# A second PSUM bank for ten of the experts' second products, and a new order of the steps with tile 0 normalized first

## The chip, the cores and the metric

The kernel runs on all eight NeuronCores of one Trainium2 chip, one batch element of 512 tokens on each; the cores exchange nothing. The metric is the device time of the slowest core, in microseconds (us). A core has a tensor engine (TensorE, PE in the rows; its weight loads are PEld), a vector engine (VectorE, DVE), a scalar engine (ScalarE, ACT), GpSimd (POOL), and a queue for transfers (SyncE, SP). Each engine takes its instructions in the order in which the program lists them; engines wait for each other by semaphores.

## The reference

Per core, X is 512 tokens by 128 channels, and four layers are added to it:

```
x = x + attention(layernorm(x))   # 16 heads of 8, window of 64, rotary embedding, projection
x = x + ffn(layernorm(x))         # 8 experts, the best 2 weighed by softmax; silu(x W1) * (x W2), then W3
x = x + scan(layernorm(x))        # selective scan: 128 channels x 16 states, delta, B, C from x
x = x + ffn(layernorm(x))         # the same experts again
```

Every expert is computed for every token and weighed (most weights are zero). All is float32; the experts' products are made of float16 pairs, high and low part, in three matmuls.

## The kernel before

X stays in SBUF as four tiles of 128 tokens. Attention goes by tile, the experts and the scan by half (two tiles, 256 tokens). There are four expert blocks b, 0 and 1 for the first expert layer (half 0, half 1), 2 and 3 for the second, and eight experts in each, so the steps `up:n` and `down:n` run over n = 8b + e from 0 to 31. The scan has 16 steps `decay:k`, `drive:k`, `state:k`, eight for each half.

The order of the work is one list written out by hand, SCHEDULE, of items `step:index`. Each engine walks the whole list and issues its own part of an item, if it has one, so moving an item moves it on each engine that has a part in it. The steps that matter here:

- `xn:t` centres and scales tile t (`center` on VectorE, L347 to L350), transposes it on TensorE (L808) and copies it out on ScalarE (L652); `qkv:t` multiplies (L818 to L820); `rope:t` and `stack:t` turn and stack queries and keys on VectorE (L364 to L375) and GpSimd (L606, L609). `stat:k` takes the statistics of tile 1 (k = 1) and of tiles 2 and 3 (k = 2) on VectorE (L339, L342) and the power on GpSimd (L599, L601); the statistics of tile 0 stand ahead of the list. `stat:1` waits for the transfer of tile 1, `qkv:0` and the transpose for the one of the first constants (k_first).
- `tr:t`, `m:k`, `red:k`, `neg:t`, `q2:t`, `p:k`, `e:k`, `v:k`, `yc:t`, `y:t`, `yt:t`, `out:t` are the rest of attention: transposed stacks, scores for the maximum, the maximum on VectorE (L388), the scores again, the exponential on ScalarE (L670), the sum over the values, the projection.
- `wh:k` makes high halves of the weights on ScalarE, `wl:k` the low halves, k = 0 to 2 on VectorE (L429) and the others on GpSimd (L615); `wd:0` and `casts:0` prepare constants of the scan.
- `up:n` makes both first products (L939 to L941) in banks 0 and 1, silu on ScalarE (L707) and the product on VectorE (L475). `split:n` makes the high half on ScalarE (L714) and the low half on GpSimd (L582; for n = 31 on VectorE, L482). `down:n` makes the second product on TensorE (L979, L981, and with the low half L987) and adds it to X on VectorE (`collect`, L493).
- `route:b` picks the experts and `gates:b` weighs them, on VectorE (L76 to L94), with a tanh on ScalarE between them (L699).

All second products use one bank, psY = bank 4, so `down:n` waits on TensorE until the product of n-1 has been added (`y_used`). Bank 5 holds the transposed stacks of attention (psD) and later the decays (psE); banks 2 and 3 hold the probabilities' scores and later the drives (psX). Before the list, TensorE runs 11 matmuls on zeros (L786).

Of the kernel before, what the change touches and what calls it, by code (L numbers as in the profile page):

```python
# [86 lines left out]
def weigh_experts(dve, chained, M, b):  # L87
# [9 lines left out]
SCHEDULE = """  # L97
stat:1 xn:0 stat:2 qkv:0 xn:1 rope:0 qkv:1 va:0 stack:0 tr:0 va:1 xn:2 rope:1 wh:0 va:2 stack:1 m:0 qkv:2 red:0 m:1
xn:3 rope:2 red:1 neg:0 tr:1 qkv:3 stack:2 e:0 q2:0 wh:1 m:2 red:2 p:0 rope:3 vz:0 tr:2 m:3 v:0 e:1 p:1 wh:2 wh:3 e:2
red:3 neg:1 m:4 stack:3 q2:1 wl:0 yc:0 v:1 red:4 p:2 tr:3 y:0 p:3 m:5 e:3 yt:0 wl:1 v:2 red:5 yc:1 v:3 neg:2 m:6 wl:2  # L100
wl:3 wl:4 q2:2 red:6 va:3 y:1 p:4 out:0 wh:4 wh:5 wh:6 wl:5 red:7 m:7 e:4 wl:6 yt:1 e:5 neg:3 p:5 out:1 norm:0 q2:3
v:4 p:6 e:6 norm:1 norm:2 v:5 yc:2 wl:7 casts:0 wd:0 enter:0 p:7 y:2 route:0 e:7 up:0 gates:0 v:6 yc:3 wl:8 wh:7 wh:8
v:7 yt:2 up:1 split:0 split:1 wl:9 y:3 out:2 up:2 down:0 wh:9 yt:3 up:3 split:2 wh:10 down:1 up:4 wl:10 out:3 norm:3
down:2 split:3 up:5 wh:11 norm:4 norm:5 split:4 split:5 down:3 up:6 enter:1 wl:11 down:4 up:7 down:5 split:6 split:7
up:8 route:1 gates:1 up:9 down:6 split:8 up:10 down:7 norm:6 split:9 split:10 up:11 down:8 norm:7 norm:8 up:12 down:9
split:11 split:12 scan_in:0 up:13 down:10 delta_1:0 down:11 delta_2:0 up:14 parts:0 split:13 down:12 inputs_B:0 up:15
decay:0 drive:0 drive:1 split:14 state:0 down:13 decay:1 state:1 inputs_C:0 drive:2 decay:2 down:14 split:15 drive:3
decay:3 state:2 state:3 down:15 gather:0 norm:9 drive:4 drive:5 norm:10 norm:11 state:4 state:5 decay:4 decay:5
scan_in:1 gather:1 delta_1:1 drive:6 decay:6 drive:7 delta_2:1 inputs_C:1 gather:2 parts:1 fill:0 fill:1 state:6
state:7 decay:7 decay:8 inputs_B:1 drive:8 drive:9 decay:9 state:8 state:9 gather:3 scan_sum:0 decay:10 scan_out:0  # L110
decay:11 norm:12 norm:13 drive:10 drive:11 norm:14 state:10 decay:12 state:11 gather:4 decay:13 enter:2 decay:14
drive:12 drive:13 decay:15 state:12 state:13 up:16 drive:14 route:2 gather:5 up:17 drive:15 split:16 gates:2 up:18
down:16 split:17 split:18 state:14 up:19 down:17 split:19 state:15 up:20 down:18 gather:6 split:20 up:21 gather:7
scan_sum:1 down:19 split:21 scan_out:1 norm:15 norm:16 up:22 norm:17 down:20 up:23 split:22 enter:3 down:21 up:24
split:23 split:24 down:22 up:25 route:3 down:23 gates:3 up:26 down:24 split:25 up:27 down:25 split:26 split:27 up:28
down:26 up:29 split:28 down:27 up:30 down:28 split:29 split:30 up:31 down:29 split:31 down:30 down:31
"""
# [4 lines left out]
                                      "inputs_C", "scan_out")]  # L122
LOW_ON_VECTOR = (0, 1, 2)
SPLIT_ON_VECTOR = (BLOCKS * E - 1,)
STATS = ((0,), (1,), (2, 3))


def layers(nc, sb, psum, sem, X, K, W, M, x_in, x_out, dram, groups, loaded):
# [185 lines left out]
    with nc.Block() as block:  # L314

        @block.vector
        def _(dve):
# [167 lines left out]
            def collect(n):  # L485
# [296 lines left out]
        def _(pe):  # L782
# [183 lines left out]
            def down(n):  # L966
# [56 lines left out]
            def decay(k):  # L1023
# [200 lines left out]
```

## Time and profile before

| | us |
|---|---|
| median of 3 runs (lowest to highest) | 162.07 (161.38 to 162.21) |
| the profiled execution | 161.57 |
| span of its slowest core (core 4) | 159.8 |
| spans of cores 0 to 7 | 159.5, 155.8, 159.0, 155.9, 159.8, 155.8, 159.5, 157.9 |

The span runs from the first to the last instruction of a core; 1.77 us of the profiled execution lie outside it. Busy time on core 4, as a share of the span: TensorE 86%, VectorE 78%, ScalarE 58%, GpSimd 51%. In rows of the timeline the first number is the start, the second the duration, both in us; a bracket at the end gives the engine's idle time just before, and what ended it. The granted clock is a share of TensorE's full clock.

### The profile page before, as it was taken

What the parts mean: (1) busy time and instruction counts of PE and PEld (TensorE: products, weight loads), DVE (VectorE), ACT (ScalarE), POOL (GpSimd) and SP (SyncE); (2) the same over time, 40 slices, a digit from 0 to 9 for tenths busy, and PEclk for the clock granted to TensorE, in tenths of its full rate; (3) what the DMA queues carried; (4) which work ended last, traced back from release to release, by engine and by line L of the source; (5) the groups of instructions that cost most, each with busy time, mean ns of one, the idle gap of its engine ahead of it and who ended that gap; (6) DMA issues with size and microseconds to landing.
All of it is one profiled execution on the core that took longest, in us unless ns stands there. A gap on an engine that the chain in (4) does not pass through costs nothing.

```text
span 159.8 us, 4412 instructions; the slowest of 8 cores (155.8 to 159.8 us)
## 1 busy us (share of the span) xinstructions
PE 137.2 (86%) x1673; PEld 100.8 (63%) x1673; DVE 124.7 (78%) x334; ACT 93.2 (58%) x189; POOL 81.2 (51%) x92
## 2 busy tenths in 40 slices
PE   6567999979999999989987779397889999999972
PEld 2154665554578987879775445245467867889861
DVE  4376798899667695786789999989999968776672
ACT  3014139994599977456897436445765554545540
POOL 3453123244208979477134966068456985446350
PEclk9955699999999999999999999959999999999998
DMA  5999700000000000000000000000000000000001
GB/s 46 288 279 299 279 6 0 4 4 4 0 6 0 4 2 0 4 2 0 4 0 0 4 0 0 0 6 0 2 0 0 4 0 4 0 0 33 6 0 33
DMA packets 2116, 5.29 MB, mean 33 GB/s; under 512 B 240, under 2 KB 1328, under 8 KB 1712
## 3 DMA queue, kind: packets, MB, share of 16 engines
q1 hardware_dynamic: 1952, 4.96, 10.6%
q8 instruction: 13, 0.21, 0.6%
q10 hardware_dynamic: 144, 0.07, 0.1%
q14 instruction: 7, 0.06, 0.1%
HBM read 4.76 MB, written 0.26 MB: 31 GB/s over the span
## 4 chain that ended last, share of the span: by engine, by line
PE 54%; DVE 18%; ACT 12%; issue 7%; POOL 3%; DMA 3%; SPq 1%; DVEq 0%; ACTq 0%; POOLq 0%
PE bank L939 7%; PE bank L941 6%; PE bank L940 6%; PE bank L1019 6%; PE bank L841 5%; DVE m_hf L475 4%; ACT s_abar L764 4%; PE bank L979 3%; DMA X<-x_dram 3%; PE bank L987 3%; PE bank L981 3%; PE bank L898 2%; DVE a_mx L388 2%; PE bank L818 2%; PE bank L855 1%
## 5 line engine op out<-in xcount | busy, mean ns | idle before, releaser
L582 POOL TENSOR_TENSOR m_hl<-m_hf,m_hh 128x512 f16<-128x512 f32 x31 | 35.7, 1162 | 25.3 <-ACT m_hh L714 25.2
L475 DVE TENSOR_TENSOR m_hf<-m_su,bank 128x512 f32<-128x512 f32 x32 | 21.9, 683 | 13.5 <-ACT m_su L707 5.8
L707 ACT ACTIVATE m_su<-bank 128x512 f32<-128x512 f32 x32 | 19.1, 596 | 13.7 <-PE bank L941 13.4
L592 POOL TENSOR_TENSOR s_hc<-s_hst,s_Crep 128x512 f32<-128x512 f32 x16 | 20.2, 1271 | 13.3 <-DVE s_hst L546 7.5
L1019 PE MATMUL bank<-s_parts,k_sel 128*128 128x256 f16 x128 | 18.5, 287 | 6.6 <-ACT s_abar L764 5.5
L714 ACT CAST m_hh<-m_hf 128x512 f16<-128x512 f32 x32 | 19.6, 615 | 7.5 <-DVE m_hf L475 7.5
L493 DVE SCALAR_TENSOR_TENSOR X<-bank,m_gate,X 128x128 f32<-128x128 f32 x64 | 19.3, 344 | 2.8 <-PE bank L987 2.2
L764 ACT ACTIVATE s_abar<-bank,k_first 128x256 f32<-128x256 f32 (+1 forms) x32 | 13.4, 470 | 12.0 <-PE bank L1019 12.0
L979 PE MATMUL bank<-w_w3h,m_hh 128*128 128x128 f16 x128 | 17.7, 219 | 3.0 <-DVE X L493 2.0
L1019 PEld LDWEIGHTS bank<-s_parts,k_sel 128*128 128x128 f16 x128 | 11.7, 101 | 13.3 <-ACT s_abar L764 8.6
L939 PE MATMUL bank<-m_xh,w_w2h 128*128 128x256 f16 x64 | 17.5, 273 | 1.0 <-DVE m_hf L475 1.0
L939 PE MATMUL bank<-m_xh,w_w1h 128*128 128x256 f16 x64 | 17.5, 273 | 0.6 <-ACT m_su L707 0.4
L981 PE MATMUL bank<-w_w3l,m_hh 128*128 128x128 f16 x128 | 17.7, 219 | 0.0
L941 PE MATMUL bank<-m_xh,w_w2l 128*128 128x256 f16 x64 | 17.4, 273 | 0.0
L940 PE MATMUL bank<-m_xl,w_w2h 128*128 128x256 f16 x64 | 17.4, 273 | 0.0
L941 PE MATMUL bank<-m_xh,w_w1l 128*128 128x256 f16 x64 | 17.4, 273 | 0.0
L940 PE MATMUL bank<-m_xl,w_w1h 128*128 128x256 f16 x64 | 17.4, 272 | 0.0
L979 PEld LDWEIGHTS bank<-w_w3h,m_hh 128*128 128x128 f16 x128 | 12.4, 98 | 5.5 <-issue 3.5
L987 PE MATMUL bank<-w_w3h,m_hl 128*128 128x128 f16 x128 | 12.4, 219 | 0.9 <-POOL m_hl L582 0.9
L841 PE MATMUL bank<-k_second 128*128 128x512 bf16 x32 | 10.5, 411 | 2.5 <-DVE a_q2T L398 1.1
L981 PEld LDWEIGHTS bank<-w_w3l,m_hh 128*128 128x128 f16 x128 | 12.5, 98 | 0.2
L388 DVE TENSOR_REDUCE a_mx<-bank 128x4 f32<-128x512 f32 x16 | 10.3, 684 | 2.6 <-PE bank L855 2.5
(157 smaller groups left out, 293.6 us busy)
## 6 DMA issues: line engine op xcount, KB each, us to landing
w_w<-w_dram SPq DMA_DIRECT2D x3, 1024.0 KB, 11.7
k_sel<-sel_dram SPq DMA_DIRECT2D x1, 512.0 KB, 11.2
k_first<-first_dram SPq DMA_DIRECT2D x1, 297.0 KB, 4.9
k_second<-second_dram SPq DMA_DIRECT2D x1, 256.0 KB, 4.8
X<-x_dram SPq DMA_DIRECT2D x2, 64.0 KB, 3.4
X<-x_dram SPq DMA_DIRECT2D x1, 128.0 KB, 5.1
w_BC<-BC_dram SPq DMA_DIRECT2D x1, 128.0 KB, 11.0
out_dram<-X SPq DMA_DIRECT2D x1, 128.0 KB, 1.7
```

Source lines behind the costliest of these rows:

```text
L475: dve.tensor_tensor(hf[:, n % 2, :], su[:, n % 2, :], v, ALU.mult).then_inc(h_ready, 1)
L493: ins = dve.scalar_tensor_tensor(X[:, t0 + i, :], psY[:, i * P:(i + 1) * P], gate[:, b, i, e:e + 1], X[:, t0 + i, :], ALU.mult, ALU.add)
L582: pool.tensor_tensor(hl[:, n % 4].rearrange("p c t -> p (c t)"), hf[:, n % 2, :], hh[:, n % 4].rearrange("p c t -> p (c t)"), ALU.subtract ...
L592: pool.tensor_tensor(hc[:, k % 4], hst[:, p], Crep[:, s, :].unsqueeze(1).broadcast_to([P, 2, HT]), ALU.mult).then_inc(hc_ready, 1)
L714: act.copy(hh[:, n % 4].rearrange("p c t -> p (c t)"), hf[:, n % 2, :]).then_inc(hh_ready, 1)
L764: ins = act.activation(abar[:, p, j, first:], psE[:, j, first:], ACT.Exp, scale=W["A"][:, g:g + 1])
L939: pe.matmul(out, wh, xh[:, b, :], start=True, stop=False)
L940: pe.matmul(out, wh, xl[:, b, :], start=False, stop=False)
L941: return pe.matmul(out, wl, xh[:, b, :], start=False, stop=True)
L979: pe.matmul(out, hh[:, slot, c, tok], W["w3h"][:, e, c, :], start=(i == c == 0), stop=False, skip_group_check=True)
L981: pe.matmul(out, hh[:, slot, c, tok], W["w3l"][:, e, c, :], start=False, stop=False, skip_group_check=True)
L1019: ins = pe.matmul(bank[:, j, :], K["sel"][:, g * P:(g + 1) * P], parts[:, s, part, low, :], start=(low == 0), stop=(low == 1))
```

## The change

Two things are changed.

First, the bank of the second products depends on n. Even n stay in bank 4. Odd n below 12 go to bank 5, odd n from 24 on to bank 2, odd n between them stay in bank 4. `down:n` now waits for the last earlier n of its own bank, and its first use of bank 5 or 2 for the last user before it. The first decay waits for the sum of n = 11, since bank 5 is its own too.

```
+EARLY_PLACES = 12
...
+    def second_place(n):
+
+        return n % 2 == 1 and (n < EARLY_PLACES or n >= (BLOCKS - 1) * E)
+
+    def psY(n):
+
+        return (bank[5] if n < EARLY_PLACES else bank[2]) if second_place(n) else bank[4]
+
+    def held_by(n):
+
+        return max([m for m in range(n) if psY(m) is psY(n)], default=None)
...
-                if n > 0:
-                    pe.wait_ge(y_used, n)
+                if held_by(n) is not None:
+                    pe.wait_ge(y_used, held_by(n) + 1)
+                elif n == 0:
+                    pe.wait_ge(to_delta_ready, 1)
+                elif n < EARLY_PLACES:
+                    pe.wait_ge(qkT_ready, NT)
                 else:
-                    pe.wait_ge(to_delta_ready, 1)
+                    pe.wait_ge(state_ready, 2 * PAIRS - 1)
...
                 if k >= 1:
                     pe.wait_ge(a_ready, k)
                 else:
-                    pe.wait_ge(qkT_ready, NT)
+                    pe.wait_ge(y_used, EARLY_PLACES)
```

Second, the list has the same items in another order. Its beginning, before and after:

```
-stat:1 xn:0 stat:2 qkv:0 xn:1 rope:0 qkv:1 va:0 stack:0 tr:0 va:1 xn:2 rope:1 wh:0 va:2 stack:1 m:0 qkv:2 red:0 m:1
...
+xn:0 qkv:0 vz:0 stat:1 stat:2 xn:1 qkv:1 va:0 rope:0 stack:0 tr:0 va:1 rope:1 xn:2 m:0 qkv:2 stack:1 red:0 tr:1 va:2
```

What else moves on an engine:

- VectorE: `rope:1` ahead of `xn:2`; `wl:0`, `wl:1` together behind `red:4`; `neg:2` ahead of `yc:1`; `casts:0` from behind `yc:2` to behind `up:13`; `gates:0` from behind `up:0` to behind `y:3`; `down:1` and `down:2` a little earlier or later among `up:4`, `up:5`; `route:1` from behind `up:8` to ahead of it, `gates:1` behind `down:5`; `delta_2:0` ahead of `down:11`; `down:13`, `down:14` ahead of `state:0`, `drive:2`.
- ScalarE: `tr:1` ahead of `va:2`, `wh:0` and `wh:1` behind `xn:3`; `va:3` behind `tr:2`; `tr:3` behind `e:3`; `wd:0` from behind `e:6` to behind `tr:3`; `wh:6` behind `yt:1`, `wh:7` behind `e:5`, `wh:8` ahead of `split:0`; `split:15` ahead of `inputs_C:0`; `decay:6` ahead of `scan_in:1`, `decay:7` ahead of `parts:1`; `split:26`, `split:28` ahead of `up:27`, `up:29`.
- TensorE: `tr:1` ahead of `m:1`; `wd:0` from behind `v:5` to behind `m:5`; `yt:0` behind `v:3`; `v:4`, `out:1` ahead of `p:5`; `up:1` ahead of `yt:2`; `up:5` between `down:1` and `down:2`, with `down:3` next; `up:8` and `route:1` ahead of `down:5`; the decays from the fourth on somewhat earlier; `gather:4` to `gather:6` later.
- GpSimd: `vz:0` first; `wl:9` between `split:0` and `split:1`; `split:15` ahead of `state:0`.

## Rows read from the trace of the kernel before

**Rows 1.** Cores: span, and granted clock of TensorE over it.

```profile
core 4: 159.8 us, clock 0.955
core 5: 155.8 us, clock 1.000
...
core 7: 157.9 us, clock 0.963
```

**Rows 2.** Core 4, timeline of the start, one row for each step.

```profile
1.16 0.42 SPq L1079 DMA_DIRECT2D k_first<-first_dram  x1
1.21 4.58 PE L786 MATMUL bank<-a_idle 128*128 128x512 bf16 x11 [1.21 <-DVE a_idle L326]
3.88 0.58 POOL L601 TENSOR_TENSOR a_rstd<-a_spread,m_power 128x1 f32<-128x1 f32 x1
6.31 0.29 DVE L339 BATCH_NORM_STATS2 a_st<-X 128x6 f32<-128x128 f32 x1 [2.92 <-DMA X<-x_dram]
7.20 0.30 PE L808 MATMUL psT<-k_first,a_xn 128*128 128x128 f32 x1 [1.40 <-DVE a_xn L350]
9.21 0.42 DVE L364 TENSOR_TENSOR a_rot_cos<-bank,k_first 128x256 f32<-128x256 f32 x1 [1.02 <-PE bank L820]
```

**Rows 3.** Core 4, transfers: issue, size, us from issue to landing.

```profile
k_first<-first_dram SPq DMA_DIRECT2D x1, 297.0 KB, 4.9
```

**Rows 4.** Timelines: the same first rotation (`rope:0`) on cores 5 and 7.

```profile
8.14 0.42 DVE L364 TENSOR_TENSOR a_rot_cos<-bank,k_first 128x256 f32<-128x256 f32 x1 [0.97 <-PE bank L820]
7.91 0.42 DVE L364 TENSOR_TENSOR a_rot_cos<-bank,k_first 128x256 f32<-128x256 f32 x1 [0.44 <-PE bank L820]
```

**Rows 5.** Core 4, stretches: busy time of PE, PEld, DVE, ACT, POOL; clock; DMA.

```profile
8.00:12.00 4.00, 2.75 (x12) 2.14 (x13) 2.84 (x8) 0.64 (x2) 2.34 (x4) 0.60 0.93 279
104.00:108.00 4.00, 3.93 (x23) 1.73 (x21) 3.57 (x6) 1.80 (x5) 2.49 (x2) 0.57 0.02 6
```

**Rows 6.** Timelines: the first expert's product on cores 4, 5 and 7, in this order.

```profile
47.42 0.69 DVE L475 TENSOR_TENSOR m_hf<-m_su,bank 128x512 f32<-128x512 f32 x1 [0.66 <-ACT m_su L707]
43.91 0.69 DVE L475 TENSOR_TENSOR m_hf<-m_su,bank 128x512 f32<-128x512 f32 x1 [0.66 <-ACT m_su L707]
45.37 0.69 DVE L475 TENSOR_TENSOR m_hf<-m_su,bank 128x512 f32<-128x512 f32 x1 [0.66 <-ACT m_su L707]
```

**Rows 7.** Core 4, VectorE's low weights (min/median/max ns), and GpSimd beside the third.

```profile
L429 DVE SCALAR_TENSOR_TENSOR w_w1l<-w_w,w_w1h x1: 681/681/681, 27.8 to 27.8; 128x512 f16<-128x512 f32 x1
...
L429 DVE SCALAR_TENSOR_TENSOR w_w3l<-w_w,w_w3h x1: 1659/1659/1659, 34.1 to 34.1; 128x512 f16<-128x512 f32 x1
33.99 1.17 POOL L615 TENSOR_TENSOR w_w2l<-w_w,w_w2h 128x512 f16<-128x512 f32 x1 [3.91 <-ACT w_w L681]
```

**Rows 8.** Core 4, waits of TensorE for the sums: total us, times, longest.

```profile
PE bank L979 <- DVE X L493: 2.0, 5, 0.8
```

**Rows 9.** Core 4, timeline: TensorE at `down:5`, `up:10`, `down:11`, behind idle time.

```profile
63.00 0.22 PE L979 MATMUL bank<-w_w3h,m_hh 128*128 128x128 f16 x1 [0.36 <-DVE X L493]
68.80 0.28 PE L939 MATMUL bank<-m_xh,w_w2h 128*128 128x256 f16 x1 [0.64 <-DVE m_hf L475]
77.32 0.22 PE L979 MATMUL bank<-w_w3h,m_hh 128*128 128x128 f16 x1 [0.37 <-DVE X L493]
```

**Rows 10.** Core 4, a stretch of the scan, columns as in rows 5.

```profile
92.00:104.00 12.00, 8.21 (x71) 4.93 (x64) 11.38 (x24) 5.96 (x15) 4.89 (x6) 1.00 0.00 0
```

**Rows 11.** Core 4, timeline of the last three second products and their sums.

```profile
153.90 0.61 DVE L493 SCALAR_TENSOR_TENSOR X<-bank,m_gate,X 128x128 f32<-128x128 f32 x2
154.00 0.62 ACT L714 CAST m_hh<-m_hf 128x512 f16<-128x512 f32 x1 [0.84 <-DVE m_hf L475]
154.65 0.22 PE L979 MATMUL bank<-w_w3h,m_hh 128*128 128x128 f16 x1 [0.79 <-ACT m_hh L714]
156.28 0.22 PE L979 MATMUL bank<-w_w3h,m_hh 128*128 128x128 f16 x1 [0.80 <-DVE X L493]
157.15 0.61 DVE L493 SCALAR_TENSOR_TENSOR X<-bank,m_gate,X 128x128 f32<-128x128 f32 x2 [1.01 <-PE bank L987]
```

More of the change, by code:

```diff
@@ L97 @@
 SCHEDULE = """
-stat:1 xn:0 stat:2 qkv:0 xn:1 rope:0 qkv:1 va:0 stack:0 tr:0 va:1 xn:2 rope:1 wh:0 va:2 stack:1 m:0 qkv:2 red:0 m:1
[L99 to L116, printed above, removed]
+xn:0 qkv:0 vz:0 stat:1 stat:2 xn:1 qkv:1 va:0 rope:0 stack:0 tr:0 va:1 rope:1 xn:2 m:0 qkv:2 stack:1 red:0 tr:1 va:2
@@ new lines @@
+m:1 xn:3 rope:2 red:1 neg:0 stack:2 qkv:3 q2:0 wh:0 red:2 rope:3 m:2 wh:1 e:0 p:0 tr:2 m:3 v:0 va:3 red:3 neg:1 e:1
+wh:2 p:1 stack:3 m:4 e:2 wh:3 q2:1 yc:0 red:4 v:1 e:3 p:2 wl:0 wl:1 tr:3 y:0 red:5 neg:2 yc:1 p:3 m:5 wl:2 wl:3 wl:4
+wd:0 v:2 v:3 yt:0 m:6 wh:4 wh:5 q2:2 red:6 e:4 y:1 p:4 out:0 m:7 yt:1 wh:6 e:5 red:7 neg:3 wl:5 v:4 out:1 p:5 norm:0
+wl:6 norm:1 q2:3 norm:2 yc:2 wh:7 p:6 e:6 wl:7 wl:8 v:5 enter:0 p:7 y:2 route:0 e:7 up:0 wh:8 yc:3 v:6 v:7 split:0
+up:1 wl:9 yt:2 y:3 gates:0 split:1 wh:9 out:2 up:2 down:0 yt:3 up:3 out:3 split:2 norm:3 split:3 up:4 wh:10 down:1
@@ new lines @@
+norm:4 up:5 wh:11 norm:5 down:2 down:3 wl:10 split:4 split:5 up:6 enter:1 split:6 down:4 wl:11 up:7 route:1 up:8
+down:5 split:7 gates:1 up:9 down:6 split:8 split:9 up:10 split:10 down:7 norm:6 norm:7 up:11 down:8 norm:8 up:12
+split:11 split:12 down:9 scan_in:0 up:13 casts:0 down:10 delta_1:0 delta_2:0 down:11 up:14 parts:0 split:13 inputs_B:0
+down:12 up:15 decay:0 drive:0 drive:1 down:13 split:14 decay:1 split:15 state:0 state:1 inputs_C:0 down:14 decay:2
+drive:2 drive:3 state:2 state:3 decay:3 decay:4 down:15 norm:9 drive:4 gather:0 decay:5 drive:5 norm:10 norm:11
@@ new lines @@
+state:4 state:5 decay:6 scan_in:1 delta_1:1 drive:6 drive:7 delta_2:1 inputs_C:1 decay:7 fill:0 gather:1 gather:2
+parts:1 fill:1 inputs_B:1 state:6 state:7 decay:8 decay:9 drive:8 drive:9 state:8 gather:3 scan_sum:0 decay:10 state:9
+scan_out:0 decay:11 norm:12 norm:13 drive:10 drive:11 decay:12 norm:14 state:10 state:11 decay:13 enter:2 decay:14
+drive:12 drive:13 state:12 decay:15 state:13 up:16 gather:4 gather:5 drive:14 route:2 up:17 drive:15 split:16 gates:2
+up:18 down:16 split:17 split:18 gather:6 state:14 up:19 split:19 down:17 state:15 up:20 split:20 down:18 up:21
@@ L117 @@
+scan_sum:1 gather:7 down:19 scan_out:1 norm:15 split:21 up:22 norm:16 norm:17 down:20 up:23 split:22 enter:3 down:21
+up:24 down:22 split:23 split:24 up:25 route:3 down:23 gates:3 up:26 split:25 split:26 down:24 up:27 down:25 split:27
+up:28 split:28 down:26 up:29 down:27 up:30 split:29 split:30 down:28 up:31 down:29 split:31 down:30 down:31
 """
@@ L984, in down @@
                 for i in range(HTILES):
-                    out, tok = psY[:, i * P:(i + 1) * P], slice(i * P, (i + 1) * P)
+                    out, tok = psY(n)[:, i * P:(i + 1) * P], slice(i * P, (i + 1) * P)
                     for c in range(HC):
```

5 lines of the change are left out of this document (2 added, 3 removed).

## The prediction, made before the changed kernel was timed

> **What bounds the kernel now.** I read the list of cores first, since the slowest core is the time. The cores are not alike: core 5 runs at the full clock (2.4 GHz) throughout and needs 155.8 us, core 4 needs 159.8 at a mean clock of 0.955, core 7 lies between them with 157.9 [rows 1]. Next I looked for where they part, in the timelines of several cores side by side. At the first rotation core 4 is 9.21 - 8.14 = 1.07 late against core 5 [rows 2, 4]; at the first expert's product it is 47.42 - 43.91 = 3.51 late [rows 6]; of the 4.0 at the end only 0.5 comes after that. So 3.5 of the 4.0 us arise in the start and in the attention, and everything behind them passes a delay on one for one: nothing between 47 us and the end has slack that takes it up. The 1.07 is the wait of tile 0 for tile 1's transfer: tile 0's power is done at 4.46, but `stat:1` stands ahead of `xn:0` on VectorE and its transfer lands at 6.31, so TensorE sits idle for 1.40 us between its matmuls on zeros and the first transpose at 7.20 [rows 2]. The other 2.44 is clock: in 8 to 12 us core 4 is granted 0.60 of it on average, so most of that stretch is at the half level (1.2 GHz) [rows 5], behind that idle piece. Core 7's first rotation came at 7.91 [rows 4], not late at all, and it too lost the clock some microseconds later; that cost it 45.37 - 43.91 = 1.46 [rows 6]. Behind the attention TensorE is the bound in the expert blocks, ScalarE and VectorE in the scan (VectorE busy 11.38 of 12 us in a piece of it [rows 10]), TensorE again to the end. The view of waits says what holds TensorE up among the experts: 2.0 us in five waits for the sums [rows 8]; the end of the trace tells the rest.
>
> **The start.** With `xn:0` first, VectorE scales tile 0 at 4.5 and is done at 4.8. What comes last then is k_first, issued at 1.16 and landing 4.9 later, at 6.06 [rows 2, 3]; TensorE's matmuls on zeros end at 5.79 [rows 2]. The transpose moves from 7.20 to about 6.2. `stat:1` and `stat:2` are now behind it and still follow their transfers; tile 1's statistics (6.31) and GpSimd's power after it put `xn:1` at 7.9 as before, so VectorE is free for `rope:0` at 8.2. Value: 9.21 - 8.2 = 1.0; bounds 0.8 (k_first no earlier than tile 1, 6.31) and 1.07 (core 5's start). `vz:0`, a memset on GpSimd, goes ahead of that power; GpSimd is idle there, so I cost it at nothing (0.3 at most on tile 1, which nobody waits for before 8.2). A core whose tile 1 was early, like core 5, gains nothing here, but it is not the slowest.
>
> **The clock.** The idle piece in front of the transpose shrinks from 1.40 to about 0.4. That should keep the full clock on some cores, and not on all: core 7 shows that the wait between `qkv:0` and `qkv:1`, which stays, can lose it alone. Since the slowest of eight counts, one falling core is enough. The loss is 2.44 on core 4 and 1.46 on core 7 [rows 2, 4, 6]; bounds of the gain are 0 and 2.44 (no core falls). I take a worst core that loses 1.9, so 0.5: mid between the two rows. The second loss, at 104 to 108 us at 0.57 [rows 5], is worth the 0.5 above and I leave it.
>
> The Trainium skill ("TensorE: Matmul & The Clock Gate", Part 1: The HAM clock gate) states that half rate is the default and that activity releases it, at a point that varies from run to run. By that rule alone a core's loss would be partly luck and my term somewhere from nothing to all of it; the two kinds of cores in one execution agree with it.
>
> **Attention.** The order changes in some fifteen places, most with one answer: the item had slack and keeps it. `rope:1` ahead of `xn:2`, `tr:1` ahead of `m:1` shift TensorE by 0.1 or 0.2 and VectorE, which the chain follows there, by less. The one with a price is `wl:2`. Today the third of VectorE's low weights takes 1.66 us where the first took 0.68, and GpSimd runs its own low weights beside it, from 33.99 on [rows 7]. In the new order ScalarE makes the scaled weights for GpSimd later (`wd:0` and `tr:3` go ahead of `wh:4`), so the next piece of GpSimd's starts behind `wl:2`. That gives back up to 0.98. `wd:0` also leaves the place between `e:6` and `enter:0` on ScalarE and `casts:0` the one on VectorE, which brings `enter:0` 0.5 forward; but `e:7`, which still stands behind `p:7`, lets only 0.2 of it through. And `wh:7` and `wh:6` now stand in front of exponentials. Value 0.3; bounds -0.5 (one of the weight pieces of 1.05 ahead of `e:5` or `e:6` comes half into the way) and 1.0.
>
> The Trainium skill ("SBUF — State Buffer", Who interferes with whom) states that a VectorE instruction with two SBUF inputs and a GpSimd instruction that reads SBUF exclude each other, the second to issue waiting in full. With that rule the price is a matter of a few tenths in the issue times: 0.98 if the two miss each other, nothing if they meet again elsewhere. The row of 1.66 agrees.
>
> **The experts of blocks 0 and 1.** Of the five waits for sums, in order of time, n = 5 (0.36) and n = 11 (0.37) lie here [rows 9], and both are odd and below 12: the second bank takes them away, 0.7. Behind `gates:1` VectorE's product of `up:9` is late, and TensorE waits 0.64 for it in the second half of `up:10` [rows 9]; with `route:1` a step earlier and `gates:1` behind `down:5`, ScalarE's tanh has time, and VectorE does the 1 us of picking while TensorE makes `up:8`. At most 1.3 together. `down:3` right behind `down:2` needs the low half of n = 3 soon after that of n = 2, and GpSimd takes 1.16 for each: that can cost 0.5 again. Value 0.6, bounds 0 and 1.3.
>
> **The scan.** `split:15` earlier on ScalarE and GpSimd, `decay:7` ahead of `parts:1`, more decays ahead: all shorten TensorE's waits, but VectorE is busy through most of this stretch [rows 10] and has the same work. Its wait for bank 5 costs nothing: `parts:0`, for which the first decay waits anyway, stands behind `down:11` on VectorE. `delta_2:0` ahead of `down:11` delays that sum; `down:12` uses bank 4 and needs only n = 10, so nobody waits. Value 0, bounds -0.5 and 0.7 (the part of VectorE's 0.6 us of idle time in 92 to 104 [rows 10], with as much around it).
>
> **The end.** In block 3, n = 21 and n = 24 keep their waits (both bank 4, like the n before them). n = 30 and n = 31 lose theirs. Today TensorE waits 0.79 and 0.80 there [rows 11]. The view puts the first down to ScalarE's cast, but that is the cast of n = 31; n = 30 waits for the sum of n = 29, which ends at 154.51 and lets it start at 154.65. Without it `down:30` starts at 153.9, when `down:29` is through. Next `down:31` waits for the cast, done at 154.62, and starts at 154.7; VectorE makes the low half from 154.66 to 155.3, TensorE finishes at about 155.8, and the last sum starts at 155.9 instead of 157.15 [rows 11]. Value 1.2, bounds 0.8 (only the last wait goes) and 1.25.
>
> **Sum.** 1.0 + 0.5 + 0.3 + 0.6 + 0 + 1.2 = 3.6. The profiled execution would go from 159.8 to 156.2 of span and, with the 1.77 us outside, from 161.57 to 157.97. The median of the runs shown is 0.50 above that execution; less 3.6 it gives 158.5.
>
> **Rivals.** (1) No core loses the clock in the attention: for it speak core 5 and the two of the table that end with it, 1 and 3 (a start like the one all would have now), against it core 7. It gives 1.9 more: 156.6, and 156.1 if the loss at 104 us goes too. (2) Only the start and the end come through: the new order of attention and experts gives back what the bank saves there, and a worst core loses 2.4 of clock as now. For it speaks that the chain changes engine every few items; 2.2 gain, 159.9. (3) The order costs what it saves in all: `wh:6` and `wh:7` (1.05 each) hold up `e:5` and `e:6`, and with a pair of low halves back to back that is 2.5 or more. Against it: nothing else of ScalarE's grows there, since the pieces only move. Within 0.5%, say 162. (4) Slower: the full clock is lost in the scan. Between 92 and 104 TensorE is busy for 8.21 of 12 us only [rows 10], and behind that it already falls for some of the 4 us from 104 [rows 5]; the new order makes it earlier with its decays and so leaves longer pauses behind them. The 10 us of half clock at the start cost 2.44, 0.24 for each; to eat the 3.6 and 0.8 on top (0.5%) it must last 18 us longer, from about 92 to 112 us on the slowest core. It would give 163. For it speaks only the fall at 104.
>
> **Chances.** Forecast (157.5 to 159.5) 0.50; (1) 0.15; (2) 0.22; (3) 0.08; (4) 0.05. A measurement of this kernel can't tell less than 0.5% (0.8 us) from no change. The first three are all faster: 0.87; same 0.08; slower 0.05. The range leaves out the better part of (1) and (3), (4): from 155.9 to 160.8.
>
> **What would show it.** In the profile of the changed kernel: the first transpose near 6.2 on every core and `rope:0` near 8.2; no wait of L979 for L493 at n = 5, 11, 30, 31; the last sum 2.0 us behind the one of n = 29, now 157.15 - 153.90 = 3.25 [rows 11]; the cores' spread, with at least one mean clock below 0.98; VectorE's third low weight at 0.68. The prediction fails if k_first lands later than tile 1's data, if all cores keep the full clock, or if the first expert's product of a core at full clock comes later than 43.9 (then the order of attention costs).

## The result, and the profile after

| | before | after |
|---|---|---|
| median (lowest to highest), us | 162.05 (161.38 to 162.21) | 156.56 (155.96 to 159.28) |
| the profiled execution, us | 161.57 | 155.96 |
| span of its slowest core, us | 159.8 (core 4) | 154.0 (core 0) |

The ratio is 0.9646, 95% interval 0.9583 to 0.9708: 5.5 us faster, at the fast end of the range (155.9 to 160.8), below the forecast's own band of 157.5 to 159.5, and 1.9 below the predicted 158.5. Of every kernel some executions are some per cent longer, with a lower clock on a core or a die: ratios and intervals leave them out, medians keep them. Lines from L312 on stand 12 later in the kernel after, those of the second products and of the scan on TensorE 16 later.

The list of cores after (to be held against [rows 1]):

```profile
core 0: 154.0 us, clock 0.974
core 1: 153.0 us, clock 1.000
core 2: 151.9 us, clock 1.000
core 3: 152.7 us, clock 0.985
core 4: 153.4 us, clock 0.985
core 5: 153.4 us, clock 0.986
core 6: 153.8 us, clock 0.974
core 7: 153.1 us, clock 0.985
```

Two things moved. A core at full clock went from 155.8 to 151.9, and the slowest core now stands 2.1 behind such a core, where it stood 4.0 behind. Core 1 is a riddle of its own: full clock, and yet 1.1 more than core 2.

The timeline of core 0 after, the slowest: first transpose, first rotation, first expert's product, and the last sums (answers to [rows 2, 4, 6 and 11]):

```profile
5.88 0.40 PE L820 MATMUL psT<-k_first,a_xn 128*128 128x128 f32 x1
7.89 0.42 DVE L376 TENSOR_TENSOR a_rot_cos<-bank,k_first 128x256 f32<-128x256 f32 x1 [0.24 <-PE bank L832]
45.49 0.69 DVE L487 TENSOR_TENSOR m_hf<-m_su,bank 128x512 f32<-128x512 f32 x1 [0.79 <-ACT m_su L719]
...
149.29 0.61 DVE L505 SCALAR_TENSOR_TENSOR X<-bank,m_gate,X 128x128 f32<-128x128 f32 x2
150.05 0.69 DVE L494 TENSOR_TENSOR m_hl<-m_hf,m_hh 128x512 f16<-128x512 f32 x1
150.66 1.32 DVE L505 SCALAR_TENSOR_TENSOR X<-bank,m_gate,X 128x128 f32<-128x128 f32 x4
```

The transpose was at 7.20 and is at 5.88; the rotation was at 9.21. The sums of n = 30 and n = 31 now stand in one group of four of 0.66 a pair; the second pair starts 150.66 + 0.66 - 149.29 = 2.0 behind the sum of n = 29, where it started 3.25 behind, and 2.0 was predicted.

Stretches of core 0 after, columns as in [rows 5]:

```profile
8.00:12.00 4.00, 2.66 (x15) 2.20 (x14) 3.27 (x10) 0.72 (x3) 1.71 (x4) 0.69 0.99 312
12.00:16.00 4.00, 3.49 (x24) 2.01 (x25) 3.03 (x7) 1.38 (x3) 1.27 (x2) 0.50 0.94 310
```

The half clock (0.50 is 1.2 GHz) still comes, behind the pauses at 8 to 12 us. Its price shows at the first expert's product, at 45.49, where core 2 (full clock, same rotation at 7.91) has 43.36.

The waits of TensorE for the sums on core 0 after, against five and 2.0 us in [rows 8] (the two left are n = 21 and n = 24), and the third low weight of VectorE from the groups by form, against 1659 ns in [rows 7]:

```profile
PE bank L995 <- DVE X L505: 0.5, 2, 0.3
```

```profile
L441 DVE SCALAR_TENSOR_TENSOR w_w3l<-w_w,w_w3h 128x512 f16<-128x512 f32 x1 | 0.7, 681 | 0.0
```

Where the 5.8 us of span went, by the starts of the same instructions (the first rotation; VectorE's product of `up:n`, here "n", for n = 0, 15, 16 and 31) and the end of the span. The columns "slowest" compare core 4 before with core 0 after, "full clock" core 5 before with core 2 after:

| stretch | predicted | slowest | full clock |
|---|---|---|---|
| start, to the first rotation | 1.0 | 1.32 | 0.23 |
| clock in the attention | 0.5 | 0.29 | - |
| attention, to n = 0 | 0.3 | 0.32 | 0.31 |
| experts of blocks 0, 1 (n = 0 to 15) | 0.6 | 0.98 | 0.97 |
| scan (n = 15 to 16) | 0 | 1.48 | 1.04 |
| blocks 2, 3 (n = 16 to 31) | 0 | 0.22 | 0.22 |
| end | 1.2 | 1.17 | 1.13 |
| sum | 3.6 | 5.78 | 3.90 |

The clock term is what is left of 47.42 - 45.49 after the start and 0.32. The largest error is the scan. Four of the other cores paid there for a fall of the clock which core 0 was spared. Core 4, where n = 15 to 16 takes 35.49 in place of 34.65:

```profile
108.00:112.00 4.00, 4.00 (x24) 2.99 (x23) 3.48 (x7) 1.70 (x5) 2.32 (x2) 0.60 0.00 0
```

### The profile page after: what moved, and what is told of

It is laid out like the page before. It is cut to its first block, busy times and chain, and to the rows that moved or that the text cites. A ratio compares the mean times of both kernels' runs of the same rounds, so it can differ in the third digit from the quotient of the medians.

```text
span 154.0 us, 4412 instructions; the slowest of 8 cores (151.9 to 154.0 us)
## 1 busy us (share of the span) xinstructions
PE 134.5 (87%) x1672; PEld 100.4 (65%) x1673; DVE 123.7 (80%) x334; ACT 93.6 (61%) x189; POOL 81.0 (53%) x92
## 4 chain that ended last, share of the span: by engine, by line
PE 48%; DVE 17%; ACT 15%; issue 10%; POOL 7%; DVEq 0%; POOLq 0%; ACTq 0%
PE bank L853 6%; PE bank L951 5%; DVE m_hf L487 5%; PE bank L953 4%; PE bank L952 4%; PE bank L1035 4%; PE bank L798 3%; POOL s_hc L604 3%; DVE s_hst L563 3%; PE bank L1003 3%; PE bank L995 2%; PE bank L997 2%; POOL m_hl L594 2%; ACT a_prob L682 2%; ACT m_su L719 2%
## 5 line engine op out<-in xcount | busy, mean ns | idle before, releaser
L1035 PE MATMUL bank<-s_parts,k_sel 128*128 128x256 f16 x128 | 17.7, 274 | 6.0 <-ACT s_abar L776 5.3
L1035 PEld LDWEIGHTS bank<-s_parts,k_sel 128*128 128x128 f16 x128 | 11.0, 98 | 12.1 <-ACT s_abar L776 7.7
L682 ACT ACTIVATE a_prob<-bank 128x512 f32<-128x512 f32 x16 | 8.7, 594 | 5.4 <-PE bank L892 5.2
```

What stands on the lines that cost most here:

```text
L1035: ins = pe.matmul(bank[:, j, :], K["sel"][:, g * P:(g + 1) * P], parts[:, s, part, low, :], start=(low == 0), stop=(low == 1))
```

## The experiments

Twelve kernels in four sets, each set on one chip of its own and with its own runs of the kernel before: b_bank, b_start, b_clamp and a_onebank; a_again, a_scanback, a_more and a_hot; a_hot_gate, a_hot_start and b_hot; a_best. At full clock a stretch such as n = 15 to n = 16 repeats within 0.05 us from core to core and from set to set, while the medians move with the clock, so stretches are compared first.

**The bank alone, in the old order** (b_bank). The list, against that of the changed kernel:

```diff
-xn:0 qkv:0 vz:0 stat:1 stat:2 xn:1 qkv:1 va:0 rope:0 ...
+stat:1 xn:0 stat:2 qkv:0 xn:1 rope:0 qkv:1 va:0 stack:0 ...   (the whole list of before)
```

> The kernel before with the second bank alone, in the old order. If the bank's waits are a cost of their own, the waits for the sums at n = 5, 11, 30 and 31 are gone and a core at full clock ends 1.2 us sooner for the last two and up to 0.7 for the others: 155.8 becomes 153.9 to 154.6, and the time falls by as much, to 160.2 to 160.9. If another wait stands right behind them (the cast or the low half of n = 30 and 31, VectorE's queue), under 0.5 us comes of it: 161.6 or more.

161.26 us (ratio 0.9923, 0.9882 to 0.9963; 10 runs), between the two times expected. From VectorE's product of n = 31 to the end of the last sum it takes 3.30 us in place of 4.47, as in the changed kernel, and TensorE's waits for the sums fall to the two of blocks 2 and 3:

```profile
PE bank L995 <- DVE X L505: 0.5, 2, 0.3
```

So the term of the end, 1.17, belongs to the bank. n = 15 to 16 stays at 35.68, the clamp of the scan at 1.16 us. The waits at n = 5 and n = 11 are gone too. In this set a third level of clock lay over n = 4 to 12 (last section), so their worth can only be read between cores that had it alike: n = 0 to 15 takes 36.89 on core 1 here and 37.05 on core 1 of b_start, each granted 0.86 in 52 to 72 us. In the old order the two waits are thus worth 0.2, where 0.7 stood in the rows.

**Tile 0 first, alone** (b_start).

```diff
-stat:1 xn:0 stat:2 qkv:0
+xn:0 stat:1 stat:2 qkv:0
```

> The kernel before with xn:0 moved ahead of stat:1 and nothing else. By the prediction's steps the first rotation comes near 8.2 us on every core, and the slowest core loses less of its clock: 1.0 plus 0.5 us, 162.05 to 160.5; cores at full clock stay at 155.8. The rival says that the idle piece ahead of the first transpose is what costs the clock on the late cores, and that without it the loss of the slowest core falls to core 7's 2.1 us or less over 155.8: 159.7 or less. If the clock's fall has nothing to do with it, only the 1.0 comes: 161.0.

159.96 us against 162.21 (0.9843, 0.9769 to 0.9917): 2.2 us for one item moved one place. In its profiled execution the first expert's product comes at 43.20 to 43.92 on seven cores and at 46.01 on one; in that of the bank alone (old start, same chip) at 44.07 to 47.47, past 45.4 on six of eight. The one late core, core 6, shows why. Its timeline, the transposes of tiles 0 and 1:

```profile
5.14 0.33 PE L808 MATMUL psT<-k_first,a_xn 128*128 128x128 f32 x1
8.50 0.33 PE L808 MATMUL psT<-k_first,a_xn 128*128 128x128 f32 x1 [1.51 <-DVE a_xn L350]
```

What held up tile 1 is on VectorE:

```profile
5.33 0.29 DVE L339 BATCH_NORM_STATS2 a_st<-X 128x6 f32<-128x128 f32 x1 [0.48 <-DMA X<-x_dram]
7.45 0.48 DVE L339 BATCH_NORM_STATS2 a_st<-X 128x6 f32<-128x128 f32 x2 [1.61 <-DMA X<-x_dram]
8.13 0.32 DVE L350 TENSOR_SCALAR a_xn<-X,a_mv,a_rstd 128x128 f32<-128x128 f32 x1
```

Tiles 0 and 1 were early there, but the data of tiles 2 and 3 landed late, and their statistics (`stat:2`, at 7.45) stand ahead of `xn:1` on VectorE. TensorE idled 1.51 us between the two tiles; its granted clock was 0.50 in 12 to 16 us. The start's gain is thus two: 1 us or so of waiting, and a full clock on most cores.

**The order without the bank** (a_onebank).

```diff
-        return n % 2 == 1 and (n < EARLY_PLACES or n >= (BLOCKS - 1) * E)
+        return False
```

> The changed kernel with one bank for all second products again, in the new order. If the bank is worth what its waits say, the end costs 1.2 us more, and in blocks 0 and 1 the waits of n = 5 and 11 come back with one for n = 3, which the new order puts right behind n = 2 (about 0.8): 1.2 to 2.7 us, from 156.6 to 157.8 to 159.3. If the order alone has done it, the time stays within 0.5 us of the changed kernel's.

159.33 us (0.9793, 0.97 to 0.9886). A core at full clock has 154.1, so by spans the order alone is worth 1.7 and the bank on top of it 2.2; by stretches, which leave out that this core started 0.44 early, 1.3 and 2.7. The end, to the last sum, is back at 4.47, and n = 5 to 10 takes 12.14 where the changed kernel needs 10.74 and the one before 11.51. TensorE on core 2:

```profile
55.47 0.22 PE L995 MATMUL bank<-w_w3h,m_hh 128*128 128x128 f16 x1 [1.39 <-ACT m_hh L726]
```

This is `down:3` right behind `down:2`, waiting for the sum of n = 2, which VectorE makes from 54.73 to 55.33 behind `norm:5` (the row names ScalarE's cast, which is of a later n). The waits of 0.36 at n = 5 and of 0.64 at `up:10` [rows 9] are gone here, too; this one took their place. With one bank this order loses 0.63 between n = 5 and n = 10, with two it gains 0.77: the halves of the change are worth more together than apart. n = 10 to 15 takes 13.71 with one bank or two and in either order: the wait of 0.37 at n = 11 is gone and nothing is gained, as TensorE then waits longer for ScalarE ahead of `up:15`. Full-clock cores, before and after:

```profile
77.52 0.27 PE L939 MATMUL bank<-m_xh,w_w1h 128*128 128x256 f16 x1 [0.43 <-ACT m_su L707]
```

```profile
76.01 0.27 PE L951 MATMUL bank<-m_xh,w_w1h 128*128 128x256 f16 x1 [1.05 <-ACT m_su L719]
```

**The scan: who holds up the clamp.** In the second half of the scan VectorE's clamp of 128x256 (`delta_1:1`) takes 1.18 us before and 0.29 after. Timelines of GpSimd and VectorE, before (core 5), after (core 2):

```profile
92.80 2.49 POOL L592 TENSOR_TENSOR s_hc<-s_hst,s_Crep 128x512 f32<-128x512 f32 x2 [1.84 <-DVE s_hst L546]
94.26 1.18 DVE L507 TENSOR_SCALAR s_ez<-s_ez 128x256 f32<-128x256 f32 x1 [0.37 <-ACT s_ez L724]
```

```profile
91.44 2.57 POOL L604 TENSOR_TENSOR s_hc<-s_hst,s_Crep 128x512 f32<-128x512 f32 x2 [2.01 <-DVE s_hst L558]
92.59 0.29 DVE L519 TENSOR_SCALAR s_ez<-s_ez 128x256 f32<-128x256 f32 x1
```

Before, GpSimd's second product (each 1.27) begins at 94.02 (92.80 + 2.49 - 1.27), the clamp 0.24 later, and the clamp ends 0.15 after GpSimd. After, the clamp comes 0.1 ahead of GpSimd's second product. In the kernel before I made GpSimd wait for the clamp (b_clamp):

```diff
             def state(k):
...
+                if k == 5:
+                    pool.wait_ge(ez_clamped, 2)
```

> The kernel before, with GpSimd's sixth product of the scan (state:5) made to wait until VectorE has done its clamp of the second half's delta (L507). Contention theory: that clamp takes 1.18 us before and 0.29 in the changed kernel, with the same operands, since GpSimd's product runs beside it; kept apart it takes 0.3, and everything behind it comes 0.9 us sooner: a core at full clock 155.8 to 154.9. Decay theory: the scan's 1.0 us came from the decays that are issued earlier; then the clamp may get short but the first product of block 2 comes no sooner than 115.6 on a core at full clock, and the time is the same or, by GpSimd's delay, longer.

160.35 us (0.9897, 0.9819 to 0.9975). The clamp takes 0.29, n = 15 to 16 goes from 35.69 to 35.02, and cores at full clock have 155.2 and 155.4 where they had 155.8. Core 4:

```profile
93.26 1.27 POOL L594 TENSOR_TENSOR s_hc<-s_hst,s_Crep 128x512 f32<-128x512 f32 x1 [1.84 <-DVE s_hst L546]
94.71 0.29 DVE L507 TENSOR_SCALAR s_ez<-s_ez 128x256 f32<-128x256 f32 x1 [0.37 <-ACT s_ez L726]
95.17 1.27 POOL L594 TENSOR_TENSOR s_hc<-s_hst,s_Crep 128x512 f32<-128x512 f32 x1 [0.64 <-DVE s_ez L507]
```

So 0.67 of the 1.04 is this one meeting. The clamp alone is 0.89 shorter; that GpSimd's delay took back the other 0.2 is likely, but not shown. In the second set I undid the order between `up:15` and `up:16` in the changed kernel (a_scanback; a_again is the changed kernel unaltered, beside it):

```diff
-... drive:1 down:13 split:14 decay:1 split:15 state:0 ...   (items 181 to 253 of the list)
+... drive:1 split:14 state:0 down:13 decay:1 state:1 ...   (the same items as before has them)
```

> The changed kernel with the schedule between up:15 and up:16 in the old order, all else as changed. Theory A (the microsecond of the scan came from the order of the scan, by keeping VectorE's clamp clear of GpSimd's product): the clamp of the second half takes 1.18 us again instead of 0.29, first expert product of block 1's end to that of block 2 (n = 15 to n = 16) takes 35.6 to 35.7 us instead of 34.65, full-clock core 152.9, time about 1.0 above the changed kernel's. Theory B (it came from decay:8 made 3 us earlier, TensorE's wait of 2.47 us gone): TensorE's long wait is back, the stretch is longer by 1.0, but the clamp stays at 0.29. Theory C (the two engines met by the phase which the expert section gave them, not by the scan's order): clamp 0.29, stretch within 0.2 of 34.65, no change of time.

> The changed kernel once more, unaltered, as the yardstick on the same chip for the three kernels of this set. A core that keeps the full clock should again show 151.8 to 152.1 us of span, with the clamp of the second half of the scan at 0.29 us. If the stretch of granted clock 0.81 at 52 to 72 us, which the kernels in the old order showed on every core of the last set, belongs to the chip's state and not to the order, it should show here too and put about 1 us on every core (152.9); if the new order keeps clear of it, no core shows it. Both theories: time 156 to 157.

The clamp is back at 1.18 and n = 15 to 16 at 35.70, as theory A had it; theory C falls. TensorE's long wait came back with them (2.48 us, `decay:8`), so this run alone doesn't part A from B. b_clamp does: there every decay kept its place, only the clamp was freed, and the wait shrank from 2.47 to 1.12 by itself. The total was missed: 159.06 us against 157.62 of a_again, cores at full clock at 153.7 to 154.4 where 152.9 was expected (151.2 to 152.1 on most of a_again's). By stretches the miss is 1.5: n = 16 to 20 takes 10.67 in place of 9.13, and the same mechanism stands behind that too, in the gates of block 2 (core 4, VectorE and GpSimd):

```profile
116.10 0.84 DVE L83 TENSOR_TENSOR m_pick<-k_first,m_idx 128x32 f32<-128x32 f32 x1
118.44 1.15 DVE L93 TENSOR_TENSOR m_pick<-m_pick,m_w 128x32 f32<-128x32 f32 x1
...
115.74 1.16 POOL L594 TENSOR_TENSOR m_hl<-m_hf,m_hh 128x512 f16<-128x512 f32 x1 [0.33 <-ACT m_hh L726]
118.39 1.16 POOL L594 TENSOR_TENSOR m_hl<-m_hf,m_hh 128x512 f16<-128x512 f32 x1 [1.50 <-ACT m_hh L726]
```

These two steps take 0.19 us each otherwise; here they end 0.04 after GpSimd's low half. a_again showed the clock level of 0.81 on no core, nor did any other kernel of this set in its profile: as far as these four sets show, a chip either has it or not.

**A bank for n = 19, 21, 23 too** (a_more).

```diff
-        return n % 2 == 1 and (n < EARLY_PLACES or n >= (BLOCKS - 1) * E)
+        return n % 2 == 1 and (n < EARLY_PLACES or n >= 19)
```

> The changed kernel with the second bank (bank 2, a drives' bank) already from n = 19 instead of n = 25, so for n = 19, 21 and 23 also. Theory A (a wait of TensorE for a sum counts in full wherever TensorE is the bound): the waits of 0.17 us at n = 21 and 0.29 us at n = 24 are gone and with them 0.4 to 0.5 us of span, full-clock core 151.4 to 151.5. Theory B (VectorE holds the pace in blocks 2 and 3 and the next wait takes their place): waits gone from the rows, but full-clock core 151.8 to 151.9 and no change of time.

157.55 us, against 157.62 of the unaltered one. The last two waits for sums are gone, and n = 16 to 31 takes 33.39 in place of 33.48: 0.1 for 0.46 of waiting removed, since TensorE's wait for VectorE at 130 us grows from 0.20 to 0.53. Theory B, nearly in full.

**Zeros in the pauses** (a_hot): matmuls on zeros into bank 0, which is free in both places.

```diff
-xn:1 qkv:1 ... rope:1 xn:2 ... decay:8 decay:9 ... gather:3 ... decay:11 ... decay:13 enter:2 decay:14
+xn:1 hold:0 qkv:1 ... rope:1 hold:1 xn:2 ... decay:8 hold:2 decay:9 ... hold:3 gather:3 ... hold:4 decay:11 ... hold:5 decay:13 enter:2 hold:6 decay:14
+HOLD = (5, 2, 4, 3, 2, 4, 3)
+            def hold(k):
+                keep_busy(bank[0][:], HOLD[k])
```

> The changed kernel with 23 extra matmuls on zeros placed in TensorE's pauses: 5 ahead of qkv:1, 2 ahead of xn:2, and 4, 3, 2, 4, 3 ahead of decay:9, gather:3, decay:11, decay:13, decay:14. Nothing waits for their result. Theory A (what separates the slowest core from one at full clock, 2.1 us, is the half clock that follows pauses of TensorE at 8 to 16 us and at 98 to 108 us): all cores show 1.00 at 8 to 20 us and at 104 to 112, spans 151.9 to 152.5 on all, time 154.0 to 154.6. Theory B (the clock falls there by chance or by heat, whatever TensorE does): cores still lose, spans to 153.5 to 154, time 156 to 157, plus a few tenths where the extra matmuls delay a real one.

154.72 us (154.59 to 155.02; 0.9598, 0.9544 to 0.9652), the changed kernel beside it 157.62 (154.50, 156.53, 158.72 and 159.12). Of the 32 spans (8 cores, 4 executions) not one has a mean clock under 0.996, and the longest is 153.2; of the 32 of a_again 7 are under 0.99, down to 0.955 and 156.8 us, and 3 of these 7 (153.6 to 154.2 us) lie in its execution of 156.53. The best execution without zeros is as short as any with them: what the zeros take away is the bad ones. The same stretch on core 5, first of a_again, then of this kernel:

```profile
8.00:12.00 4.00, 2.78 (x15) 2.33 (x15) 3.28 (x11) 0.64 (x2) 2.26 (x4) 0.73 0.96 344
```

```profile
8.00:12.00 4.00, 3.52 (x23) 1.97 (x21) 3.73 (x11) 1.68 (x4) 2.68 (x4) 1.00 1.03 328
```

So the half clock follows the pauses and isn't chance alone, though in a_again, too, most cores keep the clock with the pauses. The slowest of 8 cores decides, so a fall on one in five spans is enough to spoil most executions. What remained were full-clock cores of two kinds, up to 152.3 and from there to 153.2. They part at one instruction, the last of the gates of block 2: in the profiled execution it takes 1.18 on the five cores of 152.5 and more and 0.17 on the other three. VectorE and GpSimd on cores 1 and 2 of the changed kernel (the riddle of core 1 above), core 1 first:

```profile
117.38 1.18 DVE L94 TENSOR_TENSOR m_gate<-m_pick 128x16 f32<-128x16 f32 x1
117.37 1.16 POOL L594 TENSOR_TENSOR m_hl<-m_hf,m_hh 128x512 f16<-128x512 f32 x1 [0.59 <-ACT m_hh L726]
...
117.11 0.17 DVE L94 TENSOR_TENSOR m_gate<-m_pick 128x16 f32<-128x16 f32 x1
117.12 1.20 POOL L594 TENSOR_TENSOR m_hl<-m_hf,m_hh 128x512 f16<-128x512 f32 x1 [0.59 <-ACT m_hh L726]
```

A hundredth of a microsecond decides who goes first. Where GpSimd does, a step of 0.17 takes 1.18, and n = 16 to 20 takes 10.10 in place of 9.13; where VectorE does, GpSimd takes 1.20 instead of 1.16.

**The last clash taken away** (a_hot_gate).

```diff
                 weigh_experts(dve, chained, M, b)
+                gates_at[b] = count[0]
...
                 pool.wait_ge(hh_ready, n + 1)
+                if n == 17:
+                    pool.wait_ge(dve_step, gates_at[2])
```

> The kernel with the extra matmuls on zeros, and GpSimd's low half of n = 17 waits until VectorE has made the gates of block 2. In the last set cores at full clock came in two kinds, 151.1 to 152.1 and 152.3 to 153.2 us: on one kind VectorE's last step of those gates took 1.18 us in place of 0.17, since GpSimd's low half had started 0.01 us ahead of it, and n = 16 to n = 20 took 10.1 us in place of 9.13. Theory A (the two exclude each other, and who issues first is left to hundredths): with the wait the step takes 0.17 on every core, n = 16 to n = 20 is 9.1 to 9.3 everywhere, all spans 151.1 to 152.2, time 153.7 to 154.1. Theory B (the second kind comes from elsewhere, or GpSimd's wait delays the product that needs its low half): some cores stay above 152.5, time 154.4 to 155.

156.38 us, and the time says little: in this set TensorE of cores 0 to 3 was granted 0.81 for parts of the expert blocks in the profiled execution, and mean clocks of 0.963 to 0.972 on these cores say the same of the others (spans 152.8 to 154.7). The other die is the test. Cores 4 to 7 have 151.3 to 152.6 in all six executions, the step takes 0.17 or 0.18 on all eight cores, and n = 16 to 20 takes 9.13 or 9.14 on all of them. Theory A. In a_hot_start below, without the wait, the profiled execution met no clash either, so the steps of one execution don't prove the cure; the spans of a_best do.

**Only the start's zeros** (a_hot_start): the kernel with `hold:0` and `hold:1` alone.

```diff
+HOLD = (5, 2)
```

> The changed kernel with only the 7 extra matmuls on zeros at 8 to 12 us (5 ahead of qkv:1, 2 ahead of xn:2), none in the scan. If each of the two pauses costs its own share, no core loses the clock at 8 to 20 us (worth up to 5 us of span on one core in the last set: 156.8 at a mean clock of 0.955), while some still lose 1.3 at 104 to 112: slowest core 153.0 to 153.6, time 155.0 to 155.5. If the start's pauses don't matter and the scan's fillers did it all, cores with 154 to 156.8 of span are back, time 156.5 or more.

157.27 us, on the same disturbed chip. On cores 4 to 7 21 of 24 spans lie at 151.3 to 152.6, and none of the eight cores of the profiled execution fell at 8 to 20 us; the three above 152.6 are 153.1, 153.3 and 153.9, and two of them have a clock of 0.985 and 0.989, the size of a fall in the scan. As far as these spans show, the start's zeros do most, the scan's the rest.

**Zeros in the kernel before** (b_hot): 2 more at the very start, and before `qkv:1`, `xn:2`, `decay:8`, `gather:3`, `decay:11`, `decay:13`, `decay:14`.

```diff
+HOLD = (5, 2, 8, 1, 2, 4, 3)
-            keep_busy(bank[0][:], 11)
+            keep_busy(bank[0][:], 13)
```

> The kernel before, with 2 more matmuls on zeros at the very start and 25 in TensorE's pauses at 8 to 16 us and in the second half of the scan. It tells how much of the gain of 5.5 us is clock. Theory A (all that parts the slowest core of the kernel before from its full-clock core, 4.0 us, is half clock behind these pauses, and the pauses are filled now): every core at 0.99 to 1.00, spans 155.4 to 156.6, time 157.5 to 158.5; the change itself would then be worth 3 to 3.5 with full clock on both sides. Theory B (order and bank also keep the clock up in some way of their own): the clock still falls on some cores, slowest span 158 to 159.5, time 160 to 161.5.

161.66 us against 162.89 (0.9934, 0.9904 to 0.9964). Both theories missed the time. As A said, no core fell to the half level behind a pause; but the level of 0.81 came on all eight from 53 or 54 us on, for some 9 us or 15, and the extra matmuls put 0.3 on the scan (35.98) and up to 0.6 on the first rotation (8.71 on core 0, 8.76 on core 1, where a core at full clock had 8.14). Cores 1, 3 and 4 hit the gates' clash (on core 1 1.18 at 121.25; n = 16 to 20 in 10.10). One stretch of core 0:

```profile
56.00:60.00 4.00, 4.00 (x43) 3.58 (x41) 2.84 (x8) 2.90 (x7) 2.76 (x4) 0.81 0.00 0
```

How much of the gain of 5.5 is clock thus stays unsettled for the medians; for the two profiled executions it is 5.8 - 3.9 = 1.9, the late tiles included.

**All together** (a_best): zeros, the wait of GpSimd, the bank from n = 19.

```diff
+HOLD = (5, 2, 4, 3, 2, 4, 3)
+                if n == 17:
+                    pool.wait_ge(dve_step, gates_at[2])
+        return n % 2 == 1 and (n < EARLY_PLACES or n >= 19)
```

> All three additions to the changed kernel together: matmuls on zeros in seven pauses, GpSimd's low half of n = 17 behind the gates of block 2, and the second bank from n = 19. Theory A (the two kinds of full-clock cores are due to the step of 1.18 us, and the half clock to the pauses): no granted clock near 0.5 on any core, that step at 0.17 on all eight, n = 20 to n = 31 at 24.26 us in place of 24.36, spans 151.2 to 152.6; time 153.7 to 154.3 where no core shows the stretch of 0.81 in the expert blocks, 156.2 to 156.5 where a die shows it. Theory B (the two kinds have another source): spans from 152.9 to 153.2 also on cores at full clock, time 154.6 to 155.

153.87 us (153.79 to 153.96), ratio to before 0.9542 (0.9504 to 0.9581): 7.2 us under the kernel before, and its executions lie within 0.2 of each other, where those of the changed kernel lay within 4.6 in the second set. The profiled one:

```profile
core 0: 151.7 us, clock 1.000
...
core 2: 151.9 us, clock 1.000
...
core 5: 151.5 us, clock 0.999
core 6: 152.1 us, clock 1.000
```

All 32 spans lie at 151.3 to 152.2, the slowest core being a full-clock core now. Theory A in all points; the step of the gates takes 0.17 or 0.18 on all eight, and no span of the 32 stands above 152.2, where a_hot had 17 of 32 above 152.3.

## Why the prediction was right and where it was wrong

- **What bounds the kernel**: right in that the slowest core was one that lost clock, before and after. "Everything behind passes a delay on one for one" held too, but the later stretches add losses of their own: up to 0.9 in the scan before (core 6), 1.2 to 1.3 in and behind the scan after (cores 3, 4, 6, 7), and 1.0 in the gates (core 1).
- **The start**: right in mechanism, the size was off, 1.32 for 1.0, outside its bounds of 0.8 to 1.07. The first rotation came at 7.5 to 8.4, not at 8.2: the slowest core by then wasn't one whose tile 1 was late. The transpose was at 5.5 to 5.9, earlier than the 6.2 that I took from k_first's landing on one core.
- **The clock**: right that some cores would keep it and not all, and near in size in the profiled execution: its worst core lost 2.13 us (45.49 - 43.36) where I took 1.9, and 0.974 on cores 0 and 6 is the mean clock under 0.98 that was asked for. That is partly luck. Core 0 of a_onebank, which has the same order, was granted 0.50 from 12 to 20 us, and its first expert's product came at 48.23, 5.3 behind core 2's 42.92 and far outside my 2.44; in other executions of the changed kernel single cores had 155.3 us at 0.978 and 157.1 at 0.953. (Core 7's loss before was 1.69, too, not 1.46, as its rotation was 0.23 earlier.) That shrinking the idle piece keeps the full clock on most cores is shown by the start alone; that the wait between `qkv:0` and `qkv:1` then loses it on some, by the zeros. On the statement of the Trainium skill, "TensorE: Matmul & The Clock Gate" (Part 1: The HAM clock gate), half rate the default and activity what releases it, the a_hot rows agree: 0.73 with the pauses, 1.00 with the zeros in them. The changed kernel still has `stat:2` ahead of `xn:1`: on its core 5 the statistics of tiles 2 and 3 wait for their data until 7.47, tile 1 is scaled at 8.15, and the clock falls behind that. I had not seen that wait; no run moves the item. I had put a core's loss partly down to luck; on the cores read it could be prevented with 7 matmuls at the start.
- **Attention**: 0.32 for 0.3, with the third low weight at 0.68 us as foretold. No run takes that piece alone, so the cause is likely and not shown.
- **Experts of blocks 0 and 1**: 0.97 for 0.6. Of the three waits priced, those at n = 5 (0.36) and `up:10` (0.64) gave 0.77 together, the one at n = 11 (0.37) nothing: n = 10 to 15 takes 13.71 in every kernel at full clock, since the next wait grew by 0.62. The other 0.2 came from n = 0 to 5 (10.59 for 10.79). The pair `down:2 down:3` was feared for GpSimd's low half; that fear was wrong, and I missed that it is the bank which makes the pair possible, at 1.40 (12.14 against 10.74).
- **The scan**: the step that failed. I set it at 0, with 0.7 at most, on the grounds that VectorE was busy with the same work; the work was the same, but 0.9 us of its busy time was waiting for GpSimd inside an instruction. 0.67 of the 1.04 at full clock is shown to be the clamp (b_clamp); what makes up the other 0.37 stays open. The remaining 0.44 on the slowest core is the fall of the clock at 104 us, which I had priced at 0.5 and left out, and which core 0 happened not to have: luck again. On cores 3, 4, 6 and 7 the half clock came behind the scan's pauses and cost more than before: 0.8 in n = 15 to 16 and 0.4 in n = 16 to 20, so 1.2 to 1.3, where a fall there had cost 0.4 to 0.9 before. That is the mechanism of rival (4) at a quarter of its size, and it cost nothing in the end only because other cores had lost as much earlier.
- **Blocks 2 and 3**: 0.22 for 0. It is there with one bank too (n = 16 to 31 in 33.49), so it belongs to the order; which item brings it stays open.
- **The end**: 1.17 for 1.2, as worked out row by row.
- **Rivals**: (1), 156.6 with no core losing clock, gave the right time for a wrong reason: cores did lose it. (2) falls with the experts and the scan, (3) and (4) with the sign. My own range holds the measured time, but only because it was wide: most terms came out larger than priced, and the scan and the start lay outside their bounds.

On the clashes the Trainium skill, "SBUF — State Buffer" (Who interferes with whom), has the rule: VectorE with two SBUF inputs, or with one in a mode that takes both ports, and GpSimd reading SBUF exclude each other, and whoever issues first keeps the ports for the whole instruction. The trace agrees in all four places: a clamp 0.29 to 1.18, picks 0.19 to 0.84 and 1.15, a gate 0.17 to 1.18, each ending 0.03 to 0.15 after GpSimd's instruction. I used the rule for one weight piece and did not look for the clamp, whose row stood 0.9 too long in the profile of before.

## What to carry to other kernels

Look through the trace for the same instruction at two durations: a row of 1.18 us where its twin takes 0.29 is a clash with GpSimd, and a tie of 0.01 us makes it appear on some cores only; put the wait on the engine that has time. Price an order together with the buffers that it needs, since together they gave more than apart: the bank 1.2 at the end of the old order and 0.2 ahead of it, 2.7 in the new one. And in a kernel whose slowest core counts, fill TensorE's pauses with work on zeros where it delays nothing: 23 matmuls took 2.9 us off the median of four executions, by sparing it the bad ones.

## What the runs showed of the hardware beyond that

- A third level of the granted clock, 0.81, for some 4 to 15 us at a stretch (estimated from rows of 4 us) in the expert blocks, where TensorE is busy 4.00 of 4.00 us. The first and the third set had it, the second and the fourth not. Where it came, the kernels in the old order had it on all eight cores, those in the new order on two (a_onebank) or on the four cores of one die. It costs a core about 1 us at 52 to 72 us (n = 0 to 15 in 37.05 on cores 0 and 1 of b_start, against 36.01; 156.8 at a mean clock of 0.982, against 155.8). "TensorE: Matmul & The Clock Gate" of the Trainium skill (Seeing it yourself) names such a level, 13/16, as a limit on peak current that takes a whole die; the row of 0.81 and the four cores of one die agree, the two cores of a_onebank (6 and 7, with 4 and 5 at 1.00) don't.
- Matmuls on zeros cost nothing where TensorE waits anyway: a core at full clock has 151.9 with 23 of them and without. Placed less well they do cost: 0.3 in the scan of b_hot.
- The record of the granted clock can miss a fall. Core 6 of the kernel before is listed at 1.00 in 8 to 16 us, and yet two matmuls of 128x256 take 1.19 us there, as on core 2, listed at 0.50; on core 5 at full clock they take 0.90. Spans are therefore read beside the clocks.
- Two VectorE steps of 128x32 and 128x16 elements can each take the whole of a GpSimd product of 1.16 us: the small size of an instruction doesn't protect it.
